# Side jobs of a graph-attention kernel two slots apart, with a second xT buffer and the second turn's flips moved

**Profiler page.** How to read it: one execution, slowest core, us unless ns; L and a number is a source line. 1 busy time by engine, 2 the same in 40 slices (tenths; PEclk the granted TensorE clock), 3 DMA queues, 4 the chain that set the end, 5 groups by cost and what they waited for, 6 DMA issues and landing times. The chain is left out here.

```text
span 972.1 us, 15898 instructions
## 1 busy us (share of the span) xinstructions
PE 900.9 (93%) x5080; PEld 682.8 (70%) x5080; DVE 690.1 (71%) x1725; ACT 703.2 (72%) x1488; POOL 413.8 (43%) x276
## 2 busy tenths in 40 slices
PE   5798999999999999999999999999999999999965
PEld 3667777676877767677776777767677776768734
DVE  4467676776777678776767877677687767778744
ACT  4677777767778786787877777777777877777632
POOL 1454444453434534453552444445344454445110
PEclk9999999999999999999999999999999999999987
DMA  2333020302222021222202222020222203100000
GB/s 81 88 82 103 5 58 12 86 27 70 55 66 57 1 80 43 66 58 64 59 2 71 53 65 58 24 76 24 69 55 66 58 1 89 35 11 13 11 12 11
DMA packets 63346, 47.75 MB, mean 49 GB/s; under 512 B 2720, under 2 KB 53024, under 8 KB 63264
## 3 DMA queue, kind: packets, MB, share of 16 engines
q1 hardware_dynamic: 62832, 46.15, 17.8%
q10 hardware_dynamic: 432, 0.59, 0.2%
HBM read 41.55 MB, written 5.18 MB: 48 GB/s over the span
## 5 line engine op out<-in xcount | busy, mean ns | idle before, releaser
L848 POOL TENSOR_TENSOR w_lo<-w,w_hi 128x1024 fp32r<-128x1024 f32 x126 | 297.3, 2381 | 388.4 <-DVE w_hi L646 388.4
L375 PE MATMUL score<-adj_r,w_hi 128*128 128x512 f32 x1024 | 313.7, 428 | 4.2 <-DVE w_lo L655 3.0
L614 DVE TENSOR_SCALAR zero_pen<-score 128x512 bf16<-128x512 f32 x256 | 175.6, 686 | 143.3 <-PE score L375 140.9
L375 PE MATMUL score<-adj_r,w_lo 128*128 128x512 f32 x1024 | 277.1, 392 | 0.0
L523 ACT ACTIVATE prob<-neg_h,neg_max 128x512 f32<-128x512 f32 x256 | 184.0, 719 | 120.1 <-DVE neg_max L624 118.1
L534 ACT COPY probT<-flip 128x512 f32<-128x512 f32 x320 | 185.1, 579 | 79.5 <-PE flip L394 78.2
L375 PEld LDWEIGHTS score<-adj_r,w_lo 128*128 128x128 f32 x1024 | 192.8, 188 | 44.1
L375 PEld LDWEIGHTS score<-adj_r,w_hi 128*128 128x128 f32 x1024 | 178.8, 190 | 56.5 <-issue 27.3
L394 PEld LDWEIGHTS flip<-ident,prob 128*128 128x128 f32 x1280 | 159.2, 140 | 70.0 <-issue 30.1
L551 ACT ACTIVATE w<-f_all,f,row_scale 128x512 f32<-128x512 f32 x252 | 200.3, 815 | 2.9 <-DMA f_all<-f_rows_dram 2.9
L624 DVE CUSTOM_DVE_ANT_0 neg_h<-score,zero_pen 128x512 f32<-128x512 f32 x256 | 177.0, 691 | 33.7 <-DVE zero_pen L614 0.6
(11 more groups left out here) (77 smaller groups left out, 736.9 us busy)
## 6 DMA issues: line engine op xcount, KB each, us to landing
adj_sb<-in_adj SPq DMA_DIRECT2D x15, 1024.0 KB, 5.9
f_all<-f_rows_dram SPq DMA_DIRECT2D x60, 256.0 KB, 9.7
xT_sb<-in_xT SPq DMA_DIRECT2D x16, 256.0 KB, 3.1
x_sb<-in_x SPq DMA_DIRECT2D x16, 256.0 KB, 4.5
out<-out_sb SPq DMA_DIRECT2D x16, 256.0 KB, 2.5
f_rows_dram<-f_rows SPq DMA_DIRECT2D x15, 64.0 KB, 1.5
adj_sb<-in_adj ACTq DMA_DIRECT2D x2, 256.0 KB, 6.5
adj_sb<-in_adj SPq DMA_DIRECT2D x2, 256.0 KB, 7.1
```

The lines of the kernel that those rows point to most:

```text
L375: mm = nc.tensor.matmul(score[s % RING][:], part[:, b, i * P:(i + 1) * P], adj_r[t.p][:, b, :], start=(part is w_hi[k] and b == 0), stop=( ...
L614: nc.vector.tensor_scalar(zero_pen[s % 2][:], score[s % RING][:], 0.0, -BIG, ALU.is_equal, ALU.mult).then_inc(s_pen, 1)
L848: nc.gpsimd.tensor_tensor(w_lo[h % 2][:, part, :], w[h % 2][:, part, :], w_hi[h % 2][:, part, :].bitcast(F32), ALU.subtract).then_inc(s_lo, 1)
```

**Old kernel.**

| | before |
|---|---|
| median of 3 runs (lowest to highest), us | 974.89 (974.78 to 975.32) |
| profiled execution: time, span, us | 973.87, 972.1 |
| TensorE matmul busy, us (share) | 900.9 (93%) |
| TensorE weight load busy | 682.8 (70%) |
| VectorE busy | 690.1 (71%) |
| ScalarE busy | 703.2 (72%) |
| GpSimd busy | 413.8 (43%) |
| mean granted clock of TensorE | 0.989 |

**Reference program.**

```python
# first layer, 4 heads of 32
support = x @ weight                                   # per head
f1, f2 = support . weight_u, support . weight_v
w = leaky_relu(f1 + f2)                                # 512 x 512 per head
masked = w @ adj                                       # rows of zeros in adj become 1e-6
attn = softmax(where(masked != 0, masked, -inf)); attn = where(masked != 0, attn, 0)
x1 = layernorm(x + tanh(attn @ support + bias + x @ proj_w.T + proj_b))
# second layer, dense
q, k, v = relu(x1 @ Wq.T + bq), relu(x1 @ Wk.T + bk), relu(x1 @ Wv.T + bv)
h = clip((q @ k.T) * mask, 0, 9e13) - 9e15 * (1 - mask)    # mask is adj
out = layernorm(x1 + softmax(h) @ v)
```

**Modification.** In the regular turn sp0, sp1 and f1 go to slots 8, 10 and 12 (from 9, 10 and 11), x1t to 14 (from 13) and q, k and v to 16, 17 and 18 (from 15, 16 and 17). The first turn gets its own smaller shifts. xT has two buffers, each with a semaphore; the load of the next graph's xT no longer stands in front of the adjacency load, but is issued a turn ahead, behind the loads of f2. In the second turn (graph 1) the last three flips of graph 0 come behind the first head tiles instead of before them, and the values, the heads' flips and everything that follows from them move by three slots (the centring by four, its side jobs by one more than elsewhere); GpSimd's inverse deviation goes behind the split of unit 2. VectorE's row scaling, with the read of f1, moves from the head of slot 12 to behind the slot's tile.

```diff
+SECOND = 1
+SECOND_LATER = 3
...
-NEXT_JOBS = {3: "f2", 9: "sp0", 10: "sp1", 11: "f1"}
+NEXT_JOBS = {3: "f2", 8: "sp0", 10: "sp1", 12: "f1"}
 DENSE_JOBS = {4: "o0", 5: "o1", 6: "o2", 7: "o3"}
-PREV_JOBS = {13: "x1t", 15: "q", 16: "k", 17: "v"}
+PREV_JOBS = {14: "x1t", 16: "q", 17: "k", 18: "v"}
+SECOND_PREV_JOBS = {15: "x1t", 17: "q", 18: "k", 19: "v"}
+SECOND_FLIPS = {4: (-3, -2), 5: (-1,)}
+SECOND_COPIES = {4: (-2, -1)}
...
-SECOND_JOBS = {4: "first_sp0", 5: "first_sp1", 7: "f2", 9: "sp0", 10: "sp1", 11: "f1"}
+SECOND_JOBS = {4: "first_sp0", 6: "first_sp1", 7: "f2", 9: "sp0", 11: "sp1", 12: "f1"}
...
+        self.later = SECOND_LATER if g == SECOND else 0
...
     def due_now(self, s, lag):
+        if self.g == SECOND and s < NB + lag:
+            return (SECOND_FLIPS if lag == LAG_T else SECOND_COPIES).get(s, ())
         return [s - lag] if self.has_tile(s - lag) else []
...
-        xT_sb = sb("xT_sb", [P, N])
+        xT_sb = [sb(f"xT_sb{i}", [P, N]) for i in range(2)]
...
-                    if t.heads:
-                        sp.wait_ge(s_side, (t.side["first_sp1"] if g == 0 else t.before.side["sp1"]) + 1)
-                        sp.nop(nofuse=True)
-                    sp.dma_start(xT_sb[:], xT[bass.ds(g + 1, 1)].rearrange("o f n -> (o f) n")).then_inc(s_xT, 16)
+                    if g < 1:
+                        load_xT(g + 1)
...
+                if g + 2 < GRAPHS:
+                    sp.wait_ge(s_side, (t.side["first_sp1"] if g == 0 else t.before.side["sp1"]) + 1)
+                    sp.nop(nofuse=True)
+                    load_xT(g + 2)
...
-                    if s == VALUES and t.prev:
+                    if s == VALUES + t.later and t.prev:
                         head_values(t)
-                    if s == HEADS and t.prev:
+                    if s == HEADS + t.later and t.prev:
                         heads_job(t)
...
-                    if s == CENTRE and t.prev:
+                    if s == CENTRE + (t.later and t.later + 1) and t.prev:
...
-                if t.prev:
+                if t.prev and not t.later:
                     inverse_std(mean_var, var_eps, rstd, s_stats, s_eps, s_rstd, g)
                 if t.heads:
                     split_lo(t.unit(2), 2, 0)
                     split_lo(t.unit(2), 2, 1)
+                if t.later:
+                    inverse_std(mean_var, var_eps, rstd, s_stats, s_eps, s_rstd, g)
```

More of the change, by code:

```diff
@@ L95, in __init__ @@
         if self.prev:
-            jobs.update(PREV_JOBS)
+            jobs.update(SECOND_PREV_JOBS if g == SECOND else PREV_JOBS)
         self.job = dict(sorted(jobs.items()))
@@ L241, in build @@
         s_x = sem("x_loaded")
-        s_xT = sem("xT_loaded")
+        s_xT = [sem(f"xT_loaded{i}") for i in range(2)]
         s_adj = [sem(f"adj_loaded{i}") for i in range(2)]
@@ L308, in load, with load_xT @@
                 sp.dma_start(dst, src).then_inc(s_weights, 16)
+            def load_xT(graph):
+                sp.dma_start(xT_sb[graph % 2][:], xT[bass.ds(graph, 1)].rearrange("o f n -> (o f) n"))\
+                    .then_inc(s_xT[graph % 2], 16)
             sp.dma_start(wp[:, 0:P], w0).then_inc(s_uv, 16)
@@ L418, in side_job @@
             def side_job(t, name):
+                xT_now = xT_sb[t.p if name[:5] == "first" else 1 - t.p]
                 if name in ("f2", "sp0", "sp1"):
-                    pe.wait_ge(s_xT, (t.g + 2) * 16)
+                    pe.wait_ge(s_xT[1 - t.p], ((t.g + 1) // 2 + 1) * 16)
                 if name == "first_sp0":
@@ L431, in side_job @@
                     for b in range(NB):
-                        mm = nc.tensor.matmul(side[b * D:(b + 1) * D, 0:P], w_f[:], xT_sb[:, b * P:(b + 1) * P],
+                        mm = nc.tensor.matmul(side[b * D:(b + 1) * D, 0:P], w_f[:], xT_now[:, b * P:(b + 1) * P],
                                               start=True, stop=True, tile_position=(0, b * D))
@@ L436, in side_job @@
                         at = (2 * int(name[-1]) + b) * P
-                        mm = nc.tensor.matmul(side[:, b * 2 * P:(b + 1) * 2 * P], xT_sb[:, at:at + P], wp[:],
+                        mm = nc.tensor.matmul(side[:, b * 2 * P:(b + 1) * 2 * P], xT_now[:, at:at + P], wp[:],
                                               start=True, stop=True)
@@ L463, in _ @@
                     for h in range(H):
-                        nc.tensor.matmul(f2_wide[h][:], w_f_wide[:, h * P:(h + 1) * P], xT_sb[:],
+                        nc.tensor.matmul(f2_wide[h][:], w_f_wide[:, h * P:(h + 1) * P], xT_sb[0][:],
                                          start=True, stop=True).then_inc(s_f2_wide, 1)
@@ L560, in _ @@
                 for s in range(SLOTS):
-                    if s == TANH and t.prev:
+                    if s == TANH + t.later and t.prev:
                         act.wait_ge(s_pre, g)
@@ L778, in _ @@
                 for s in range(SLOTS):
+                    if s in ROUND_AHEAD and g >= 0:
+                        round_at(t, ROUND_AHEAD[s])
+                    if s == 1 and g == 0:
+                        dve.wait_ge(s_weights, weights_loaded)
+                        nc.vector.tensor_tensor(bias_row[:], bias_rows[:, 0, :], bias_rows[:, 1, :],
+                                                ALU.add).then_inc(s_bias, 1)
+                    if t.has_tile(s):
+                        if s < NB:
+                            mask_dense(t, s)
+                        else:
+                            find_zeros(t, s)
+                            mask_head(t, s)
+                    if s == HEADS + t.later and t.prev:
+                        scale_heads(t)
+                        add_skip(t)
+                    if s in DENSE_JOBS and t.dense:
+                        dense_out(t, t.job[s])
+                    if t.job.get(s, "")[-3:-1] == "sp":
+                        bias_skip(t, t.job[s])
+                    if t.job.get(s) == "v":
+                        bias_v(t)
                     if s == ROW_SCALE and t.next:
@@ L798, in _ @@
                                                 .broadcast_to([P, NB, H]), ALU.mult).then_inc(s_side_read, 1)
[L799 to L819, removed]
                     if s in ROUND:
                         round_at(t, ROUND[s])
-                    if s == RESIDUAL and t.prev:
+                    if s == RESIDUAL + t.later and t.prev:
                         residual_sum(t)
```

**After the run.** New time over old: 0.9826, so faster.

The changed kernel takes 958.6 us (median of 4 runs, 956.48 to 960.03) against 975.11 us beside it: ratio 0.9826, 95% interval 0.9804 to 0.9847. It is 16.5 us faster; the forecast was 947 us, a gain of about 28 us, and 958.6 lies just outside the range.

A forecast was written before the change was run, and what follows sets the result against it. TensorE was taken to bound the steady part, idling mainly for VectorE to empty the one side bank. Sum: 974.9 - 28.5 - 4.9 - 1.4 + 1.5 + 3.5 + 1.0 = 946.1, say 947 us; range 940 to 957 us.

The forecast's parts named there:

- Spacing, forecast 28.5 us: Side bank before sp1 and f1: two slots between sp0, sp1 and f1 remove TensorE's waits, up to 28.5 us.
- 3.5 us of new wait for w_lo: Slot 16 of steady turns: wants unit 3's w_lo about 2.7 us sooner, costing about 0.25 us per turn, 3.5 us in all.
- the way to a slower kernel: Every turn: later row scaling and ScalarE's blocked copy delay w_lo over 2 us, eating 28.5 us; 977 us, slower chance 0.03.
- First turn, forecast 6.3 us: First turn: xT in two buffers starts the second adjacency load early, saving 4.9 us of wait and about 1.4 us of slow matmuls.
- The 1 us that the sum charged for the first turn's unit 1: Unit 1 of the first turn: claimed to cost about 1 us.
- Second turn, forecast 1.5 us of loss: Second turn's start: TensorE idles about 5 us against 3.2 us before, and ScalarE's logits wait for a flip; 1.5 us charged.
- a steady turn 53.8 us: Steady part: a turn takes about 53.8 us, with only about 2 us of it idle on TensorE.

**Why the prediction was right in its direction and wrong in its size.**

The change made the kernel 16.5 us faster (975.1 to 958.6 us); 947 us were forecast. The main cause of the gain is the spacing of the side jobs: TensorE no longer waits for the one side bank before sp1 and f1. In regular turns (from the third on) nothing else gives time: with the second xT buffer alone they stayed at 57.5 us, and with the jobs spaced and VectorE's row scaling in its old place they took 55.2 us (944.6 us in all). In the changed kernel they take 56.3 us, and the main cause of the shortfall is that the same change put VectorE's two small row-scaling operations behind the rounding that sets GpSimd's w_lo off. There the first of them, row_zero (128x4 elements), takes 1.16 us instead of 0.17 us, and two new waits of TensorE arise. Moving these two operations ahead of the rounding, nothing else, gave turns of 55.0 us and 941.4 us. A second shortfall lies in the first two turns, which lost time where a gain was forecast.

- Spacing, forecast 28.5 us: right in mechanism. The 17.4 us before sp1 and the 11.1 us before f1 went to nothing.
- The step that failed is the cost of moving the row scaling. The sum has no term for it; the only cost of regular turns in it is 3.5 us of new wait for w_lo (the remainder of w, made by GpSimd) of unit 3, and the prediction named the later row scaling only as the way to a slower kernel, through a late w_lo. What it did was hold up VectorE and, behind it, ScalarE: TensorE's k job waited 9.2 us in all for the copy of q and its x1t job 5.4 us for the read of f1. With these two operations ahead of the rounding again a turn is 1.34 us shorter, some 19 us over 14 turns. Making GpSimd's w_lo wait for the row scaling, with VectorE's order unchanged, brought row_zero back to 0.17 us and removed both waits, so the hold-up is GpSimd's running instruction. (The time stayed at 959.4 us, since w_lo itself then came too late.)
- The 3.5 us of wait for w_lo didn't come in the changed kernel. The prediction left w_lo at its time and moved only slot 16 forward by 2.7 us. Slot 16 did come 2.7 us earlier after f2 in the third turn, but w_lo was ready 1.2 us earlier too (37.4 us after f2, 38.6 us before), which was enough.
- From the third turn on, the forecast came to about 22 us (28.5 less 2.7 us of waits that lay in the first two turns, less 3.5); 16.5 us were measured. That they lie no further apart is luck: without the hold-up some 19 us more would have come, 35 us in all, far beyond the forecast. Listed waits add up to about 2.2 us per regular turn of the kernel before, and without them a turn is 2.5 us shorter.
- First turn, forecast 6.3 us by the early adjacency load (4.9 us of f2's wait and 1.4 us of slow matmuls): the matmuls came out as forecast, but f2 still waits 1.8 us in the changed kernel, where first_sp1 stands one slot ahead of it. The second xT buffer alone on the kernel before, with two slots between them, left no wait of f2 and gained 4.1 us by the third turn in its profile; there the value matmuls took 5.34 instead of 3.64 us, at a granted clock of 0.69 instead of 1.00. By the times of its runs the gain is 3.0 to 7.2 us, so 6.3 us isn't excluded. The 1 us that the sum charged for the first turn's unit 1 was not measured by itself.
- Second turn, forecast 1.5 us of loss by moving the last flips of graph 0 behind the first head tiles: too small. Undoing this shift alone gave 954.5 us, and f2 of the third turn 3.9 to 4.9 us earlier than in two profiles of the changed kernel. The mechanism was the one forecast (nothing to do until w_lo is there, 4.1 us). What the sum left out is that the matmuls after this gap run slow (3.8 us for two score groups that take about 2.3) and that ScalarE's copies of the last flips, which now stand behind its logits, hold the value matmuls up by 2.06 us.
- The prediction gave a steady turn 53.8 us. That is the second turn, which has no dense tiles; a regular one took 57.5 us.

In all, the first two turns were forecast to gain about 6.5 us and lost 1.1 us in the profile (0.9 us from the first matmul on, the rest before it); the regular turns were forecast at 22 us and gave 16.5. The two misses make up the 13.4 us between the forecast gain of 28.8 us and the 15.4 us between the two spans.

The trace of the kernel before held a sign of the hold-up: in its second turn VectorE's head_scale (128x16 elements) took 2.19 us and ended with a running w_lo (69.66 and 69.63 us), against 0.17 us in the turn after.

What stays open is how much of the first turn's gain the late rows of f2 (written to DRAM and loaded back for ScalarE) take in an average execution. ScalarE's wait there was 2.9 us in the kernel before, and 4.4 us in one profile of the changed kernel and 2.1 us in another; in the longer case the loads were issued 3.8 us after the store, in the shorter one 1.6 us.

**What to carry to other kernels.**

When a change reorders an engine's queue, price the small operations too: ask what each one starts on another engine, and what then runs beside the ones behind it. Where a short VectorE operation that works in SBUF is ready in time, try it ahead of the operation that releases a long GpSimd one; here that order was worth some 17 us of 959. Work that fills a gap in TensorE's queue can be worth keeping there even if it waits now and then: the empty stretch of 4.1 us here was paid twice, as idle time and as slow matmuls after it.

**What the runs showed of the hardware.**

- A 128x4 operation of VectorE took 1.16 us beside a running GpSimd subtraction of 128x1024 (2.40 us) and 0.17 us without one; it ended with that instruction (158.32 and 158.29 us). So did a 128x16 operation in the second turn of the kernel before (2.19 us against 0.17 us). VectorE's 128x512 operations that read PSUM took 0.69 us in the same stretch (zero_pen, neg_h), as elsewhere.
- After 4.1 us without a matmul TensorE's granted clock was 0.61 over the next 4.2 us, and two score groups took 3.8 us instead of about 2.3 us. After 2.06 us in front of the value matmuls these took 3.64 us, as in other turns, in one profile of the changed kernel and 5.25 us in another.
- Moving the two row-scaling operations removed 0.97 us of listed waits a turn and made the turn 1.3 us shorter; the other 0.35 us were busy time of TensorE in the profile (55.35 and 55.00 us a turn), at a granted clock of 1.00 in both.
